# A graph-attention layer: prologue reordered, edge bytes of the first pair on GpSimd, low parts on VectorE

## The diff under test

GpSimd makes the edge bytes of the first pair (`first_edges`) and of the first half of the second pair (`edges(pool, 1, 0)`). VectorE makes all 32 low parts (GpSimd made 28 of them before). In the prologue ScalarE spreads the weights of the scores, VectorE turns the `s2` scores straight from PSUM, two more evacuations go from ScalarE to VectorE, three of the four spreads of `s1` are made as one, GpSimd normalises with a two-operation form for each node block, and the row constants go from VectorE to ScalarE. In the loop nothing changes.

```diff
@@ gpsimd @@
-                pool.tensor_tensor(hn[:, gr % 4, :, :], x_sb[:, gr // GP, :, gr % GP, :], along(7), ALU.mult)\
-                    .then_inc(scaled, 1)
-                pool.wait_ge(scaled, i + 1)
-                pool.tensor_tensor(hn[:, gr % 4, :, :], hn[:, gr % 4, :, :], along(3), ALU.add)\
-                    .then_inc(hn_pool, 1)
+                for g in range(NQ):
+                    b = NQ * gr + g
+                    ins = pool.tensor_scalar(hn[:, gr % 4, g, :], x_sb[:, gr // GP, g, gr % GP, :], ln[:, 7, b:b + 1],
+                                             ln[:, 3, b:b + 1], ALU.mult, ALU.add)
+                ins.then_inc(hn_pool, 1)
...
-            for gr in range(G):
-                if gr % NT == 0:
-                    den_lows(gr // NT)
-                for w in range(1 if gr in LOW_DVE else 2):
-                    pool.wait_ge(high_ready, 2 * gr + w + 1)
-                    low_part(pool, gr, w).then_inc(low_pool, 1)
+            for q in range(CH):
+                first_edges(pool, q)
+                if q % 2:
+                    den_lows(q // 2)
+            edges(pool, 1, 0)
@@ scalar @@
+            def spread_wa():
+
+                act.wait_ge(pe_weights, 3)
+                act.activation(wa_rep[:, :, :], misc_ps[:, 128:130].rearrange("p (i o) -> p i o", o=1)
+                               .to_broadcast([P, 2, 32]), ACT.Copy).then_inc(wa_ready, 1)
...
-            signs(0, 0, (0,))
-            s2_rows(2)
-            s2_rows(3)
-            signs(0, 0, (1, 2))
+            signs(0, 0, (0, 1, 2, 3))
...
+            def row_factors():
+
+                act.wait_ge(s1col_ready, 1)
+                for i in range(2):
+                    act.activation(zmax[:, i, :], s1col[:, :], ACT.Relu, scale=(2 * i - 1) * (1.0 - ALPHA),
+                                   bias=small[:, 18 + i:19 + i]).then_inc(zmax_ready, 1)
...
@@ vector @@
             def s2_turn(i):
 
-                dve.wait_ge(s2_copied, i + 1)
+                dve.wait_ge(s2_mm, i + 1)
...
-                              s2row[:, 512 * i:512 * (i + 1)].rearrange("p (t b k) -> p t k b", b=32, k=NK))\
+                              s2_ps[i % 2][:, :].rearrange("p (t k b) -> p t k b", b=32, k=NK))\
...
+            def low(gr):
+
+                for w in range(2):
+                    dve.wait_ge(high_ready, 2 * gr + w + 1)
+                    low_part(dve, gr, w).then_inc(low_made, 1)
+
+            codes(0, 0)
             dve.wait_ge(bscaled_ready, 1)
             scaled_factors(0)
-            codes(0, 0)
+            masks(0, 0, first=True)
+            s1_turn(1)
+            scaled_factors(1)
+            low(0)
...
             scaled_factors(6)
-            first_edges(2)
+            low(5)
             scaled_factors(7)
+            low(6)
             scaled_factors(8)
+            low(7)
...
             scaled_factors(15)
             low(14)
-            edges(1, 0)
+            low(15)
             codes(1, 0)
             masks(1, 0)
```

More of the change, by code:

```diff
@@ L122, in build @@
         s1col = sb("s1col", [P, NB], f32)
-        small = sb("small", [P, 13], f32)
+        small = sb("small", [P, 20], f32)
         hn_t_high = sb("hn_t_high", [P, G // 2, NK * P], f32)
@@ L191, in build @@
         hn_act = sem("hn_act")
-        scaled = sem("scaled")
         hn_pool = sem("hn_pool")
@@ L287, in by_node, with by_quarter @@
             return bank_[:, :].rearrange("f (g t b) -> f t g b", g=NQ, t=NK)
-        def by_quarter(row, i):
-            return row.rearrange("p (g t) -> p g t", g=NQ)[:, :, NK * XP * i:NK * XP * (i + 1)]
+        def by_quarter(row, parts):
+            return row.rearrange("p (g t) -> p g t", g=NQ)[:, :, NK * XP * parts[0]:NK * XP * (parts[-1] + 1)]
         def pool_groups(gr):
@@ L335, in low_part, with first_edges, edges @@
             return eng.tensor_tensor(lo, uv32[gr % UVR][w], hi, ALU.subtract)
+        def first_edges(eng, q):
+            eng.wait_ge(adj_landed[q], 256)
+            if q >= 2:
+                eng.wait_ge(code_ready, q - 1)
+            eng.tensor_scalar(edge[:, q % 2, :], raw_slot[q].rearrange("p s c -> p (s c)"),
+                              0.0, float(EDGE), ALU.is_gt, ALU.mult).then_inc(edge_made, 1)
+        def edges(eng, n, par):
+            for s2 in range(2):
+                q = 2 * par + s2
+                if isinstance(n, int) and n == 1:
+                    eng.wait_ge(adj_landed[q], 384)
+                else:
+                    eng.wait_ge(adj_landed_pool[q], 128 * n - 128)
+                if s2 == 0:
+                    eng.wait_ge(code_ready, CH * n + 2 * par)
+                eng.tensor_scalar(edge[:, :, 2 * s2 * CC:(2 * s2 + 2) * CC].rearrange("p h (s c) -> p s h c", c=CC),
+                                  raw_rows[q].rearrange("p s (h c) -> p s h c", c=CC),
+                                  0.0, float(EDGE), ALU.is_gt, ALU.mult).then_inc(edge_made, 1)
         @block.sync
@@ L379, in _ @@
                     pool.tensor_copy(sel[:, g, q, :], ident[:, 32 * g:32 * g + 32]).then_inc(ident_ready, 1)
[L382 to L385, removed]
+            for gr in POOL_GROUPS:
                 pool.wait_ge(rstd_ready, gr // GP + 1)
@@ L489, in s2_rows @@
                                ACT.Copy).then_inc(s2_copied, 1)
+            def spread_wa():
+                act.wait_ge(pe_weights, 3)
+                act.activation(wa_rep[:, :, :], misc_ps[:, 128:130].rearrange("p (i o) -> p i o", o=1)
+                               .to_broadcast([P, 2, 32]), ACT.Copy).then_inc(wa_ready, 1)
             root(0)
[L493 to L504, removed]
+            normalise(0)
+            normalise(1)
+            spread_wa()
+            root(1)
+            evacuate(0)
+            evacuate(1)
+            normalise(4)
+            evacuate(2)
+            normalise(5)
+            evacuate(3)
+            root(2)
+            evacuate(4)
+            normalise(8)
+            evacuate(5)
+            evacuate(6)
+            normalise(9)
+            root(3)
+            evacuate(7)
+            evacuate(8)
+            normalise(12)
+            normalise(13)
+            s2_rows(0)
+            evacuate(12)
+            act.wait_ge(weights_step, 3)
+            act.activation(small[:, 3:4], small[:, 2:3], ACT.Sqrt, scale=float(F)).then_inc(bound_root, 1)
             act.wait_ge(minus_one, 1)
[L506 to L509, removed]
+            act.activation(small[:, 11:12], small[:, 7:8], ACT.Exp)
+            evacuate(14)
+            s2_rows(1)
             act.wait_ge(s1bias_ready, 1)
             act.wait_ge(s2_copied, 2)
-            signs(0, 0, (0,))
-            s2_rows(2)
-            s2_rows(3)
-            signs(0, 0, (1, 2))
+            signs(0, 0, (0, 1, 2, 3))
             def den_highs(h):
@@ L538, in _ @@
             act.wait_ge(s2_step, 2)
-            act.activation(bexp[:, 0, :], s2_turned[:, :, 0], ACT.Exp, bias=small[:, 4:5]).then_inc(bexp_ready, 1)
-            act.activation(bexp[:, 1, :], s2_turned[:, :, 0], ACT.Exp, bias=small[:, 5:6],
+            act.activation(bexp[:, 0, :], s2_turned[:, :, 0], ACT.Exp, bias=small[:, 16:17]).then_inc(bexp_ready, 1)
+            act.activation(bexp[:, 1, :], s2_turned[:, :, 0], ACT.Exp, bias=small[:, 17:18],
                            scale=ALPHA).then_inc(bexp_ready, 1)
-            act.wait_ge(weights_step, 7)
+            act.wait_ge(weights_step, 6)
             act.wait_ge(bexp_ready, 2)
             act.activation(bscaled[:, :, :], bexp[:, :, :], ACT.Copy, scale=small[:, 8:9]).then_inc(bscaled_ready, 1)
-            signs(0, 0, (3,))
+            s2_rows(2)
             act.wait_ge(bscaled_ready, 1)
             act.activation(bexp[:, :, :], bexp[:, :, :], ACT.Copy, scale=FP16_TOP).then_inc(bexp_ready, 1)
+            s2_rows(3)
             high_parts(0)
@@ L568, in _ @@
             high_parts(8)
+            row_factors()
             signs(0, 3, (0, 1))
@@ L620, in _ @@
             dve.memset(small[:, 7:8], -1.0).then_inc(minus_one, 1)
-            dve.memset(small[:, 9:10], -1.0).then_inc(minus_one, 1)
-            dve.memset(small[:, 10:11], -ALPHA).then_inc(minus_one, 1)
+            for i, factor in enumerate((-1.0, -ALPHA, ALPHA - 1.0, 1.0 - ALPHA)):
+                dve.memset(small[:, 12 + i:13 + i], factor).then_inc(minus_one, 1)
             step = [0]
@@ L640, in variances @@
                         dve.wait_ge(x_started[g], 16)
-                    for m in range(GP * i, GP * (i + 1)):
-                        ins = dve.bn_stats(stats[:, NQ * m + g, :], x_sb[:, m // GP, g, m % GP, :])
+                    for m in range(GP):
+                        ins = dve.bn_stats(stats[:, NQ * (GP * i + m) + g, :], x_sb[:, i, g, m, :])
                 after(ins)
@@ L679, in weights, with weights_largest @@
                 dve.tensor_copy(w_t, misc_ps[:, 0:F]).then_inc(weights_step, 1)
-            def weights_end():
-                dve.wait_ge(ones_ready, 1)
```

(216 more changed lines are left out.)

60 lines of the change are left out of this document (28 added, 32 removed).

## What the kernel has to compute

```python
def reference(x, adj, W, a):
    hin = maximum(layernorm(x), 0)
    h = hin @ W
    s1 = h @ a[:128, 0]
    s2 = h @ a[128:, 0]
    e = leaky_relu(s1[:, None] + s2[None, :], 0.2)
    attention = softmax(where(adj > 0, e, -9e15), axis=1)
    return x + elu(attention @ h)
```

## The kernel as it stood

| what | value |
|---|---|
| time, median of three | 993.59 us (990.75 to 993.66) |
| profiled execution, its own time | 992.82 us |
| its span | 990.8 us |
| TensorE matmul busy | 955.6 us (96%) |
| the products' busy time, 2 x 4096 that overlap | 905.4 us |
| VectorE busy | 876.3 us (88%) |
| ScalarE busy | 640.8 us (65%) |
| GpSimd busy | 729.5 us (74%), most of it in issuing loads |

### Its profile

How to read it: one execution, slowest core, us unless ns; L and a number is a source line. 1 busy time by engine, 2 the same in 40 slices (tenths; PEclk the granted TensorE clock), 3 DMA queues, 4 the chain that set the end, 5 groups by cost and what they waited for, 6 DMA issues and landing times.

```text
span 990.8 us, 24322 instructions
## 1 busy us (share of the span) xinstructions
PE 955.6 (96%) x8489; PEld 837.6 (85%) x8613; DVE 876.3 (88%) x1187; ACT 640.8 (65%) x814; POOL 729.5 (74%) x1028
## 2 busy tenths in 40 slices
PE   4878999999999999999999999999999999999997
PEld 3467888888888888888888888888888888888886
DVE  7799998899888988898899888988998889889984
ACT  5867677666666776666666776666667766666670
POOL 5359987768787877777887768778877877778800
PEclk9999999999999999999999999999999999999999
DMA  7455688879987888889888779888988988898820
GB/s 250 187 193 213 232 316 321 309 264 329 344 304 254 337 313 311 302 296 330 300 318 296 298 276 347 296 316 292 342 291 295 329 304 290 306 346 298 295 106 16
DMA packets 92605, 281.43 MB, mean 284 GB/s; under 512 B 48432, under 2 KB 56752, under 8 KB 60848
## 3 DMA queue, kind: packets, MB, share of 16 engines
q0 software_dynamic: 76800, 251.84, 69.8%
q1 hardware_dynamic: 15792, 29.44, 8.0%
HBM read 276.89 MB, written 4.19 MB: 284 GB/s over the span
## 4 chain that ended last, share of the span: by engine, by line
PE 90%; DVE 5%; issue 1%; POOL 1%; ACT 1%; DMA 1%; SPq 0%; DVEq 0%
PE acc_plus L1075 45%; PE acc_minus L1076 44%; POOL uv L335 1%; DVE uv L642 1%; PE work L1032 1%; DMA uv<-in_x_dram 1%; DVE hn L887 0%; DVE edge L770 0%; DVE plus L790 0%; DVE code L780 0%; SPq L277 0%; DVE uv L335 0%; PE acc_minus L996 0%; DVE uv L709 0%; ACT uv L534 0%
## 5 line engine op out<-in xcount | busy, mean ns | idle before, releaser
L1075 PE MATMUL acc_plus<-uv,plus 128*128 128x258 f16 x4096 | 905.4, 274 | 8.6 <-POOL uv L335 7.7
L1076 PE MATMUL acc_minus<-uv,minus 128*128 128x258 f16 x4096 | 905.2, 274 | 0.0
L271 POOL DMA_DIRECT2D raw<-in_adj_dram x960 | 664.9, 715 | 173.2 <-DVE edge L770 132.1
L430 ACT ACTIVATE code<-s2row,s_now 128x1024 int8<-128x1024 f32 x480 | 508.7, 1136 | 63.7 <-DVE plus L790 62.7
L1075 PEld LDWEIGHTS acc_plus<-uv,plus 128*128 128x128 fp8e4 x4096 | 401.7, 98 | 58.8 <-POOL uv L335 9.4
L1076 PEld LDWEIGHTS acc_minus<-uv,minus 128*128 128x128 fp8e4 x4096 | 401.7, 98 | 49.0
L770 DVE TENSOR_SCALAR edge<-raw 128x4096 uint8<-128x4096 int32 x124 | 280.4, 2303 | 9.2 <-issue 9.1
L790 DVE STREAM_TRANSPOSE plus<-code 128x1024 uint32<-128x1024 uint32 x128 | 159.4, 1245 | 56.8 <-PE acc_minus L1076 51.9
L780 DVE SCALAR_TENSOR_TENSOR code<-code,edge 128x1024 uint32<-128x1024 uint32 x128 | 157.2, 1228 | 8.0
L460 ACT ACTIVATE hn<-hn 128x256 f32<-128x256 f32 x32 | 13.3, 417 | 206.5 <-DVE hn L834 206.5
L795 DVE TENSOR_SCALAR minus<-plus 128x1024 uint32<-128x1024 uint32 x128 | 89.9, 702 | 4.4
(11 more groups left out here) (117 smaller groups left out, 308.3 us busy)
## 6 DMA issues: line engine op xcount, KB each, us to landing
raw<-in_adj_dram POOLq DMA_DIRECT2D x960, 256.0 KB, 4.6
raw<-in_adj_dram SPq DMA_DIRECT2D x64, 128.0 KB
raw<-in_adj_dram SPq DMA_DIRECT2D x32, 256.0 KB
uv<-in_x_dram SPq DMA_DIRECT2D x16, 256.0 KB, 5.5
hn<-in_x_dram SPq DMA_DIRECT2D x32, 128.0 KB, 3.7
out_dram<-hn SPq DMA_DIRECT2D x32, 128.0 KB, 4.2
w_sb<-in_L_gnn_W_dram SPq DMA_DIRECT2D x1, 64.0 KB, 3.2
a_sb<-in_L_gnn_a_dram SPq DMA_DIRECT2D x2, 0.5 KB, 3.2
```

Source lines behind the costliest of these rows:

```text
L271: eng.dma_start(raw_rows[q][32 * g:32 * g + 32, s, :], adj_view[g, q // 2, 2 * (q % 2) + s, n, :, :, :]).then_inc(landed, 16)
L430: act.activation(code[:, slot, s * CC:(s + 1) * CC], s2row[:, h * CC:(h + 1) * CC], ACT.Sign, bias=bias).then_inc(signs_ready, 1)
L1075: pe.matmul(acc_plus[par][:, 0:2 * R], plus8[slot][:, gr % NT, k, :], uv[:, j, 0:2 * R], **ends)
L1076: ins = pe.matmul(acc_minus[par][:, 0:2 * R], minus8[slot][:, gr % NT, k, :], uv[:, j, UW:UW + 2 * R], **ends)
```

## Timing with the edit

The kernel now needs 5.0% more time.

The changed kernel takes 1042.41 us in the median (1042.04 to 1043.05); the kernel before, 993.62 us beside it. The ratio is 1.0499, with a 95% interval of 1.0479 to 1.0519: 5% slower. The profiled execution has a span of 1041.0 us, against 990.8.

The account below looks back on a forecast made before the run. TensorE was taken to bound the loop, VectorE the stretch before the second pair. Factors 2 to 3 us earlier, then 62 us of VectorE work as before, net 2 us earlier: 991.5 us, range 986 to 998.

Parts of the forecast that it names:

- What bounds the kernel: In the loop TensorE bounds: 8192 products in 905 us, unchanged; VectorE bounds from scaled factors to the second pair's first masks.
- A low part on VectorE at 0.7 us: In the prologue, 28 more low parts go to VectorE, estimated at 0.7 us each, so 20 us.
- A GpSimd edge pass at 4 to 8 us: In the prologue, each GpSimd edge pass takes 4 to 8 us, from 2 ns an element with two inputs.
- What GpSimd does to VectorE: In the prologue, GpSimd might still hold VectorE's low parts at about 1 us each, against the estimated 0.7 us.
- Factors 2 to 3 us earlier: Ahead of the factors, about 5 us of edge work and a 1.1 us copy go: factors 2 to 3 us earlier.
- The way to slower: Passes of 8 us or more, low parts about 1 us: second pair 7 us late, about 1000 us; slower had chance 0.24.
- VectorE's 62 us behind the factors: Behind the factors, VectorE's scalings, low parts, codes, mask pairs and small work total 62 us, as many as before.
- The first four passes have room, the last two feed the second pair: GpSimd's first four edge passes have room; the last two start only at about 93 us and feed the second pair's first codes.

## Looking back

### Why the prediction was wrong

The main cause of the 5%: GpSimd's edge pass is one instruction of 14 us, and while it ran, VectorE's low parts (two SBUF operands) and its f32 `tensor_scalar` on 4 and on 128 columns out of SBUF stood still until it ended, or until shortly ahead of its end by the profile. With six such passes VectorE was held six times, 60.1 us in all. Six passes of the same kind whose results nobody uses, added to a kernel that takes 992.55 us, made it 1057.49 us; the change with its edge passes put back on VectorE alone took 992.55 us, as the kernel before (992.49).

- **What bounds the kernel: right.** The loop was untouched: from the second pair's first codes to the end it is 883.9 us before and 887.1 after. The 3.2 us more are TensorE's: when the last hold ends (150.4 us) it still has 80 products of the first pair to do, and it does them without a pause. The granted clock had come down to 0.50 (the 1.2 GHz level) while it idled, and the first 17 of them follow each other at 0.21 us instead of 0.11, which makes 1.8 us; the rest is the backlog of products.
- **A low part on VectorE at 0.7 us: right with GpSimd idle, wrong beside a pass.** With no pass on GpSimd it takes 0.68 us. In the change the first one inside a pass took 9 to 10 us more.
- **A GpSimd edge pass at 4 to 8 us: this step failed.** It was worked out from 2 ns an element of a two-input operation, on the thought that one input costs less. It takes 13.98 us, 3.4 ns an element. The layer norm's `tensor_scalar` on GpSimd, which the change also brought, takes 0.45 us for 128 elements, 3.5 ns each with whatever an instruction costs by itself, so the form is slow there with f32 data too. Whether its two operations are the reason was not tested.
- **What GpSimd does to VectorE: this step failed, and it made the result.** The way to slower was priced as low parts of about 1 us, the slowdown that the trace before showed beside GpSimd's instructions of 1.2 to 1.9 us, and so as 7 us in all. That was read as a rate, when it was a hold to the end of a short instruction (the lines below). A hold lasts for what is left of the pass that runs: six of them came to 60 us. With the passes cut into 16 pieces a low part took 0.76 us.
- **Factors 2 to 3 us earlier: right in direction without the holds, too small, and undone by them.** With the edge passes on VectorE the factors are scaled from 42.23 us, where it was 47.34, so 5.1 us earlier even so. VectorE's stretch behind them became longer by about as much: the second pair's first codes start at 107.27 instead of 106.91 us. In the change the factors came 12.6 us later than before, as two `tensor_scalar` ahead of them (column means, four columns) were held for 9 and 12 us.
- **VectorE's 62 us behind the factors: about 4 us too much.** With the edge passes on VectorE it goes from 43.41 us, where its codes start, to the end of the second pair's first masks at 110.5, and 9.0 us of that are four edge passes, so 58 us are left. Against the holds this is small.
- **The first four passes have room, the last two feed the second pair: hidden by the holds.** In the change no code waited for an edge byte, as VectorE was held as long as the passes ran. With the passes in pieces the long holds vanished, the codes waited 20.8 us for the last two passes and 11.0 us for the first four, so the room was missing too, and the kernel still took 1030.30 us. The pieces took 109 us in all against 84 for whole passes, so whole passes without holds should lose less, which no run shows. Only moving the passes off GpSimd gave the time back.

The trace before had the hold already. Each of VectorE's four low parts there overlaps one of GpSimd's and ends 0.54 to 0.55 us behind the end of that one, two of them as shown (start us, us; the others are 64.62 to 65.65 with GpSimd's end at 65.10, and 99.06 to 100.54 with 100.00):

```profile
51.47 1.16 POOL L335 TENSOR_TENSOR uv<-hn,uv 128x512 f16<-128x512 f32 x1
51.85 1.34 DVE L335 TENSOR_TENSOR uv<-hn,uv 128x512 f16<-128x512 f32 x1
...
59.91 1.17 POOL L335 TENSOR_TENSOR uv<-scaled_plus,uv 128x512 f16<-128x512 f32 x1 [1.23 <-ACT uv L534]
60.89 0.73 DVE L335 TENSOR_TENSOR uv<-both,uv 128x512 f16<-128x512 f32 x1
```

The Trainium skill, SBUF — State Buffer, section "Who interferes with whom", says that VectorE and GpSimd share one pair of ports as an exclusive lock for the whole instruction, which a VectorE instruction needs when it has two SBUF inputs or runs in a two-port mode. By that rule the trace agrees: held were low parts (two SBUF inputs) and two f32 `tensor_scalar` from SBUF; not held were the scalings with one operand in PSUM (0.65 to 0.68 us inside a pass), a transpose out of PSUM (0.71 us at 35.10) and a reduction (0.26 us at 45.18). For the cost of GpSimd, the same skill's GPSIMD Engine Reference, section 3.1, gives about 2.6 cycles an element for a two-input f32 add, at 1.2 GHz an estimate of 2.2 ns; this trace has 1041 ns for 512, 2.0 ns, and 3.4 ns for the `tensor_scalar` with two operations.

### What to carry to other kernels

Work given to GpSimd has a second price beside its own time: one long GpSimd instruction that reads SBUF can stop VectorE for what is left of its length, here 9 to 12 us for each pass of 14 us. So when VectorE is near the bound, ask first which of its instructions overlap the new work, what they read, and how long one GpSimd instruction is; a mild slowdown beside short ones (0.7 to 1.2 us) says nothing of what a long one does. And price a pass on GpSimd by a row of the same operation form, not by another form with fewer inputs.

### What the runs showed of the hardware

- A hold shows as busy time, not as waiting: a `tensor_scalar` on four columns has 12.37 us where it takes 0.23 us alone, and the profile names no releaser. The sign is one instruction far above its group's usual time that ends when an instruction of the other engine ends.
- Not every small `tensor_scalar` is held: two on one column took 0.14 and 0.15 us within the first pass (at 34.65 and 35.03 us), the one on 128 columns at 35.89 us was held.
- VectorE gets its turn between two passes that follow each other at once: the column means ended at 45.1 us, where the first pass ended, and the second pass took no longer for it (27.96 us for both). There was one held entry for each pass.
- A held low part ends some 1.4 us ahead of the pass by the profile (97.7 against 99.2 us, the one after it included), and two more low parts ran from 98.85 us at their usual 1.28 us for both; a held `tensor_scalar` ends with the pass. GpSimd's spans are rough in a profile, so which of the two ends is off is open.
- The hold works the other way too. A GpSimd pass that started 0.04 us behind the start of an edge pass of VectorE (34.40 us, 2.28 us long), in the kernel with six added passes whose results nobody uses, took 16.10 us where the next took 13.98.
